# Three copies out of PSUM pass from ScalarE to VectorE, and one projection comes ahead of its products with V

**Trace summary.** One profiled execution on the slowest core, in us unless ns is written; L12 is line 12 of the kernel. 1 busy time (PEld: TensorE's weight loads), 2 busy tenths in 40 slices (PEclk: granted clock), 3 DMA queues, 4 the chain that ended last, 5 costly groups with the idle time before them and its releaser, 6 DMA issues.

```text
span 447.2 us, 13091 instructions
## 1 busy us (share of the span) xinstructions
PE 398.4 (89%) x4094; PEld 235.1 (53%) x4094; DVE 321.0 (72%) x1041; ACT 332.8 (74%) x1171; POOL 213.0 (48%) x419
## 2 busy tenths in 40 slices
PE   3888999999999999999999999999988988969980
PEld 2364545564556455645564556455545545647860
DVE  4497858797879787878787879677976995652330
ACT  2277889788979797979798979797977797426840
POOL 5071371538244814571557165612461237675773
PEclk9998999999999999999999999999996999996995
DMA  8800231131113211320223021301030121467720
GB/s 256 278 21 2 69 87 37 48 95 43 55 50 91 56 39 54 87 70 25 58 82 85 10 61 32 95 0 19 28 95 1 37 74 38 155 217 198 209 89 25
DMA packets 41166, 34.37 MB, mean 77 GB/s; under 512 B 19718, under 2 KB 37263, under 8 KB 41136
## 3 DMA queue, kind: packets, MB, share of 16 engines
q1 hardware_dynamic: 36016, 24.10, 20.1%
q0 software_dynamic: 3456, 8.60, 5.4%
q10 hardware_dynamic: 1664, 1.32, 1.0%
HBM read 17.00 MB, written 10.57 MB: 62 GB/s over the span
## 4 chain that ended last, share of the span: by engine, by line
PE 54%; issue 13%; DVE 11%; ACT 10%; POOL 6%; DMA 3%; ACTq 1%; POOLq 0%; SPq 0%; DVEq 0%
PE scores_ps L855 14%; ACT probs L1178 8%; PE attn_ps L892 7%; DVE neg_max L1461 7%; PE scores_ps L1033 6%; PE misc_ps L747 6%; PE misc_ps L766 6%; PE misc_ps L779 6%; PE misc_ps L702 2%; PE scores_ps L871 2%; PE scores_ps L1015 2%; POOL v_scaled L620 2%; POOL out_x L682 2%; DMA wk<-in_L_xattn_w_k 1%; PE scores_ps L747 1%
## 5 line engine op out<-in xcount | busy, mean ns | idle before, releaser
L1178 ACT ACTIVATE probs<-scores_ps,neg_max 128x192 f32<-128x192 f32 (+7 forms) x512 | 251.5, 512 | 53.3 <-DVE neg_max L1461 48.2
L1461 DVE TENSOR_REDUCE neg_max<-scores_ps 128x1 f32<-128x192 f32 (+7 forms) x512 | 207.8, 443 | 62.1 <-PE scores_ps L871 61.5
L855 PE MATMUL scores_ps<-queriesT,keys 32*128 32x512 f32 (+7 forms) x1024 | 105.0, 449 | 10.8 <-ACT probs L1178 9.8
L1178 ACT ACTIVATION_READ_ACCUMULATOR probs<-scores_ps,neg_max 128x1 f32 x512 | 109.6, 214 | 0.0
L604 POOL TENSOR_TENSOR z_parted<-head_half,z_inv 128x16 f32<-128x16 f32 (+1 forms) x80 | 17.0, 212 | 169.1 <-DVE z_inv L1468 168.4
L892 PE MATMUL attn_ps<-probs,v_scaled 128*32 128x512 f32 (+7 forms) x1024 | 80.4, 421 | 1.4 <-POOL v_scaled L620 1.4
L855 PEld LDWEIGHTS scores_ps<-queriesT,keys 32*128 32x128 f32 x1024 | 48.1, 185 | 50.9 <-ACT probs L1178 43.0
L620 POOL TENSOR_TENSOR v_scaled<-v_rows,z_parted 128x128 f32<-128x128 f32 x128 | 49.6, 403 | 16.3 <-POOL z_parted L604 14.0
L1033 PE MATMUL scores_ps<-expertT,hT 128*128 x156 | 43.5, 404 | 2.6 <-issue 0.9
L871 PEld LDWEIGHTS scores_ps<-causal_bf,mask_rows 32*128 32x128 bf16 x640 | 23.4, 93 | 23.8 <-issue 14.0
L682 POOL DMA_INDIRECT out_x<-probs x30 | 29.4, 981 | 12.2 <-issue 6.4
(11 more groups left out here) (194 smaller groups left out, 467.1 us busy)
## 6 DMA issues: line engine op xcount, KB each, us to landing
ctx_in<-in_ctx SPq DMA_DIRECT2D x8, 512.0 KB, 3.6
probs<-regions SPq DMA_DIRECT2D x30, 130.0 KB, 2.6
x_ring<-in_x SPq DMA_DIRECT2D x7, 512.0 KB, 3.8
keys<-stage SPq DMA_DIRECT2D x112, 32.0 KB, 2.1
queriesT<-stage SPq DMA_DIRECT2D x14, 256.0 KB, 2.4
expert_rows<-in_L_ffn_expert_w SPq DMA_DIRECT2D x1, 2048.0 KB, 13.1
x_ring<-regions SPq DMA_DIRECT2D x9, 130.0 KB, 2.1
regions<-padding ACTq DMA_DIRECT2D x4, 130.0 KB, 3.2
```

Of the source, the lines that this page charges most:

```text
L855: product = nc.tensor.matmul(score_columns(tiles[g] + m, queries(kb)), keys[h][rows, kb].rearrange("p s k -> p (s k)"), queriesT[h][rows, ...
L1178: nc.scalar.activation(probs[:, slot, g, 0:L], score_columns(n, L), ACT.Exp, bias=neg_max[:, slot, g:g + 1], accum_out=z_sum[:, slot, g:g ...
L1461: nc.vector.tensor_reduce(neg_max[:, blk % RING, g:g + 1], score_columns(n, queries(KEY_BLOCKS[blk % NKB])), AX_X, ALU.max, negate=True).t ...
```

**Timings so far.**

- time, median of 3 runs: 445.5 us (444.47 to 446.93)
- profiled execution, its own time: 448.98 us
- span of its trace: 447.2 us
- TensorE (PE) busy: 398.4 us, 89%
- ScalarE (ACT) busy: 332.8 us, 74%
- VectorE (DVE) busy: 321.0 us, 72%
- GpSimd (POOL) busy: 213.0 us, 48%
- chain that ended last, by engine: PE 54%, issue 13%, DVE 11%, ACT 10%, POOL 6%, DMA 3%

**Reference program.**

```python
# attention: q = layernorm(x), k = v = ctx
qh, kh, vh = heads(q @ w_q + b_q), heads(k @ w_k + b_k), heads(v @ w_v + b_v)
score = einsum('bhqd,bhkd->bhqk', qh, kh) / sqrt(16)
score = where(causal, score, -inf)
attn = softmax(score, axis=-2)
out = einsum('bhqk,bhkd->bhqd', attn, vh).transpose(0, 2, 1, 3).reshape(B, T, D)
x = x + tanh(g_xattn[0]) * (out @ w_o + b_o)
# expert layer: h = layernorm(x)
chosen = argmax(einsum('bsh,eh->bse', h, gate_w), axis=-1)
x = x + tanh(g_ffn[0]) * (h + expert_w[chosen] applied to h)
```

**Modification.** The staging of K1 and Q1 (the second half's keys and queries of the next batch) and the copy of `attn_ps` into the second half of `attnT` leave ScalarE's program and come into VectorE's. K1 is staged by VectorE ahead of the maxima of the tenth slot (9, 0), Q1 after all maxima of that slot, and `attnT` is copied ahead of the maxima (1, 2). On TensorE, in the tenth slot, the projection Q1 changes places with the products with V. The first batch's own staging stays as it is.

```diff
@@ first_iteration (TensorE)
                 scores(0, 9, True)
+                project(1, Q1)
                 times_v(0, 7)
-                project(1, Q1)
@@ iteration (TensorE)
                 scores(b, 9, False)
+                project(c, Q1)
                 times_v(b, 7)
-                project(c, Q1)
@@ iteration (ScalarE)
-                        if (rnd, g) == (1, 1) and not first:
-                            copy_attn(f, 1)
...
-                        if (rnd, g) == (9, 0) and not last:
-                            stage_proj(c, K1)
-                        if (rnd, g) == (9, 3) and not last:
-                            stage_proj(c, Q1)
@@ VectorE
+            def stage_second(c, j):
+                a, h = PROJ[j]
+                dve.wait_ge(proj_filled[j], c + 1)
+                if not (isinstance(c, int) and c < 2):
+                    dve.wait_ge(half_loaded[h], 16 * HALF_DMAS * (c - 1))
+                nc.vector.tensor_scalar(stage[:, j, :], bank("proj", j, c), (bk if a == "k" else bq)[:, h:h + 1],
+                                        None, ALU.add).then_inc(proj_staged[j], 1)
...
+            def copy_second_attn(b):
+                dve.wait_ge(pv_done, BLOCKS * b + NKB * KD)
+                nc.vector.tensor_copy(attnT[:, 1, :], attn_ps[:]).then_inc(attn_copied[1], 1)
+
             def finishing(f, at):
+                if at == (1, 2):
+                    copy_second_attn(f)
@@ iteration (VectorE)
+                        if prep and (rnd, g) == (9, 0):
+                            stage_second(b + 1, K1)
                         maxes(b, rnd, g)
+                if prep:
+                    stage_second(b + 1, Q1)
```

**After the run.** New time over old: 0.9957, so close to no change.

| | before | after |
|---|---|---|
| time, median | 445.24 us (20 runs, 443.44 to 447.25) | 443.59 us (20 runs, 440.66 to 445.67) |
| ratio after to before | | 0.9957, 95% interval 0.9936 to 0.9978 |
| profiled execution / span | 448.98 / 447.2 us | 443.12 / 441.3 us |
| batch, from one projection K1 to the next | 43.85 us | 43.65 us |

The kernel is 0.43% faster, 1.9 us of 445.24; the interval runs from 1.0 to 2.85 us (the medians themselves lie 1.65 us apart). The batch is read from the starts of K1 in a middle batch and the one after it (190.77 and 234.62 us before, 189.09 and 232.74 after).

A forecast was written before the change was run, and what follows sets the result against it. TensorE, almost without gaps in middle batches, was taken as the bound. A loss of some 0.4 us in six batches against a like gain in seven left half a microsecond or so less: 445.0 us, between 442.3 and 448.0.

The forecast's parts named there:

- The gain in the third slot: Without attnT's copy on ScalarE, exponentials end about 0.45 us sooner; TensorE's 0.42 us wait goes, winning some 0.4 us.
- the way to come out slower: Maxima delayed on VectorE hold ScalarE back as much as the copy: about 448.3 us; over 0.5% slower had chance 0.25.
- The last batch: a step that failed: Counted among seven batches gaining some 0.4 us, VectorE's attnT copy only pushing two later maxima into idle time.
- The loss at the turn of the batch: Tenth slot: Q1 starts 0.6 us sooner, products with V follow, next scores start some 0.4 us later, in six batches.
- lose less: At the first batch's staging, with no routing ahead of it, the loss may be smaller; no size given.
- a change within 0.5%: Outcome for the whole kernel's time, given chance 0.49, against 0.26 for faster and 0.25 for slower.

**Why the prediction was right in direction and too small.**

**The main cause.** The kernel became 1.9 us faster (0.9957 of before) because the copy of attnT's second half left ScalarE's row, where it stood between two units' exponentials in the second slot of each batch after the first, and TensorE, for its scores of the third slot, waited for the second of these. With that copy alone on VectorE the kernel took 442.24 us beside 445.02, ratio 0.9931 (0.9906 to 0.9955), and TensorE's waits for exponentials fell from 9.8 to 6.8 us. With the staging and the new order, but that copy left on ScalarE, it took 445.14 us, ratio 1.0005, and the waits stayed at 9.7 us.

**The copy is not faster on VectorE.** It takes 0.68 us there and took 0.58 on ScalarE. What changed is who stands behind it: on ScalarE it was an exponential that frees a score bank for TensorE, on VectorE two maxima that, in the middle batches, are not wanted yet. The Trainium skill's page "Perfetto Trace Analysis", section "Optimizing Scalar/DVE Operations", gives ScalarE the smaller overhead on PSUM of the two engines; these traces agree with its direction, 0.58 against 0.68 us for the same copy out of PSUM. By that alone ScalarE would be the better place; the row behind the copy decided.

**The gain in the third slot: right in kind, too small.** The prediction expected that without the copy on ScalarE the exponentials would end sooner and TensorE's marked wait for them would go, about 0.4 us in each of seven batches. From the projection Q0 to the projection K0 (queries, then keys, of the next batch's first half) the two traces differ by 0.53 us on average in five middle batches: 0.49 up to the transposes behind the scores of the third slot, the rest in small gaps. What the prediction named as the way to come out slower, that late maxima on VectorE would hold ScalarE back just as much, did not happen in these batches: VectorE had been waiting there for 1.12 us before its next maximum.

**The last batch: a step that failed.** The prediction counted a gain in seven batches, since the copy on VectorE would only push maxima into time in which VectorE was idle. In the last batch VectorE has no such time: it also prepares the experts and was busy for 7.00 of 7.09 us around the third slot. The wait for exponentials fell there too, from 0.92 to 0.43 us, but `expertT` came later by the length of the copy, TensorE waited 0.61 us for it, and the stretch took 7.09 us against 6.89 with the copy left on ScalarE: 0.20 us lost in place of 0.4 gained.

**The loss at the turn of the batch: right in kind, too large.** The prediction expected that Q1, put directly behind the scores, would wait for VectorE's staging of K1 and that the products with V would then push the next scores back by some 0.4 us. Measured: 0.33 us in each of five middle turns and 0.14 in the last. Two sizes share the difference. Q1 started 0.67 us sooner, counted from the start of K1 (3.55 us behind it, before 4.22), and not 0.6. And row lengths were added up, while rows overlap at their ends in the trace: Q1 and the products were counted with 1.96 and 1.07 us, 3.03 together, but from Q1's start to the next scores only 2.89 us passed (192.64 to 195.53). The same slip stands on the side of before, where Q1 was counted with 1.96 us and 1.89 passed (194.99 to 196.88), so that only 0.07 us of it is left in the loss.

**The first batch was the largest miss at one place.** The prediction let it "lose less" at its turn. It gained 0.45 us there (from K1 to the next scores 5.80 us, before 6.25), because that batch has no routing work ahead of the staging on VectorE: its staging of K1 began with the scores (60.80 and 60.69 us), and the wait ahead of Q1 was 0.23 us, against 0.68 before. The second batch gained 0.78 us up to its K0 projection, not 0.53. The extra is not the copy's: with the copy left on ScalarE the second batch was still 0.30 us shorter than before (14.51 us from Q0 to K0 against 14.81). It includes a wait of 0.22 us of the output projection for a copy on VectorE that is missing in every changed kernel; why is not shown.

**The sum.** The prediction set a loss of 0.4 us in six turns against a gain of 0.4 us in seven batches, and the rest, half a microsecond, was the forecast. With the measured terms it is: 0.47 us gained up to the second batch's Q0 (nearly all at the first turn), 0.78 in the second batch and five times 0.53, together 3.90; five times 0.33 and once 0.14 lost at the turn, and 0.20 in the last batch, together 1.99. That leaves 1.9 us, and the timed 1.9 us (1.0 to 2.85) agrees with it. The gains between the turns came out 0.4 us above the forecast (3.2 against 2.8), the losses of the turns 1.1 below (1.3 against 2.4), so the larger mistake is the size of that loss. So 445.0 us was 1.4 us above the measured 443.59, which lies in the range of 442.3 to 448.0; a change within 0.5% was also the outcome given the best chance.

**Where the rest of the possible gain went.** Staging K1 on VectorE is worth more than the change shows. With all three copies on VectorE and the old order on TensorE the kernel took 438.06 us, ratio 0.9828 (0.9787 to 0.9869), and the wait ahead of Q1 was gone in all turns. Putting Q1 ahead of the products with V took away the 1 us of work under which the staging hides, and so cost 0.90 us in a middle batch (43.65 against 42.75 us). The prediction saw that the wait would have nothing to fill it, but set it only against the order of before and not against the same staging with the order kept.

**What to carry to other kernels.**

When a copy can be made by two engines, ask not where it runs faster but what stands behind it in each engine's row, and whether the engine that bounds the kernel waits for that; ask it for each kind of batch, since the engine that has idle time in the middle can have none at the end. Keep independent work of the bounding engine between a producer and the consumer that must wait for a copy; moving the consumer ahead only moves the wait to where nothing fills it. For small differences, add up starts of rows ("from this start to that start") and not row lengths, and treat the first and last batch apart: their rows hold other work.

**What the runs showed that was not expected.**

Neighbouring rows of TensorE overlap by about 0.07 us each in these traces: four matmuls of Q1 and sixteen with V have rows of 1.95 and 1.07 us, but took 1.89 and 1.00 us from start to start.

One and the same kernel differs from run to run by more than the change is worth, and the granted clock differs with it. Over 17 runs of the kernel before, the mean granted clock lay between 0.969 and 0.988 and the time between 448.6 and 443.07 us, the slowest run at the lowest clock and the fastest at the highest. In the profiled execution of before it fell in the last batch: the scores' matmuls behind two waits of 0.33 and 0.92 us took 2.07 us for ten, at the level of 1.2 GHz, where the same ten took 1.13 us after the change at 2.4 GHz, behind waits of 0.33 and 0.43 us. The stretches with granted clock, before (336 to 345 us) and after (334 to 340 us):

```profile
336.00:345.00 9.00, 7.84 (x39) 4.51 (x40) 6.47 (x21) 6.90 (x30) 1.58 (x5) 0.62 0.00 0
```

```profile
334.00:340.00 6.00, 4.82 (x39) 3.06 (x40) 5.91 (x18) 4.91 (x21) 0.96 (x4) 1.00 0.00 0
```

The columns are the length, then the busy time of PE, its weight loads, DVE, ACT and POOL with their instructions, then the granted clock. Some 39 matmuls of the same kinds take 9 us at 0.62 and 6 us at 1.00. That the fall comes from the waits was not tried; the kernel with the staging and the new order but the copy on ScalarE has the same two waits there (0.33 and 0.91 us) and its ten matmuls took 1.13 us, so in that execution the waits brought no fall.
